# The first key weights move to ScalarE's DMA queue, and all three chunks of the first context to SyncE's

## The edit

ScalarE's queue issues `raw_first` instead of chunk 1 of the first context. SyncE's queue issues the three chunks in order and then goes on with K1, as before. What waits for each transfer, and the work of every engine, are the same.

```diff
-                for c in (0, 2):
+                for c in range(SC):
                     sp.dma_start(ctx_in[0][:, c, :], io["ctx0"][c]).then_inc(chunk_loaded[c], 16)
-                sp.dma_start(raw_first[:], io["first"]).then_inc(kv_in["K0"], 16)
                 load_kv("K1")
                 load_kv("VL")
@@
-                act.dma_start(ctx_in[0][:, 1, :], io["ctx0"][1]).then_inc(chunk_loaded[1], 16)
+                act.dma_start(raw_first[:], io["first"]).then_inc(kv_in["K0"], 16)
                 act.wait_ge(exp_loaded, 1)
                 nc.scalar.activation(idle[:], idle[:], ACT.Exp).then_inc(exp_loaded, 1)
```

## The computation

```python
def attention(x, context):
    lat = layernorm(x_normalised, ln_l_w, ln_l_b)
    ctx = layernorm(context, ln_c_w, ln_c_b)
    q = lat @ Wq
    k, v = split(ctx @ Wkv)
    attn = softmax(clip(q @ k.T * 64 ** -0.5, -11, 11))
    return (attn @ v) @ Wo + bo

def ffn(x):
    h = silu((x @ w1_w.T) * w1_s) * ((x @ w2_w.T) * w2_s)
    h = gelu((h @ h1_w.T) * h1_s)
    h = gelu((h @ h2_w.T) * h2_s)
    return (h @ w3_w.T) * w3_s

x = x + attention(layernorm(x), ctx_1024)
return x + ffn(layernorm(x))
```

## Where the time went without the edit

| what | value |
|---|---|
| median of 3 runs | 230.05 us (229.97 to 230.29) |
| profiled execution | 229.4 us |
| its span on the slowest core (core 6) | 227.6 us |
| spans of the 8 cores | 226.4 to 227.6 us |
| TensorE busy | 220.8 us, 97% |
| VectorE busy | 169.2 us, 74% |
| ScalarE busy | 110.1 us, 48% |
| chain that ended last | PE 89%, DVE 7%, DMA 1%, issue 1% |
| granted clock, mean of a core | 0.995 to 1.000 |

### Profiler output for the unedited kernel

The page is one execution under the profiler, slowest core; times in us unless marked ns, Lnnn a source line. Parts: engine busy times, 40 slices in busy tenths (PEclk is TensorE's granted clock), DMA queues, the critical chain, the costliest instruction groups (busy, mean ns, idle before and its releaser), DMA issues.

```text
span 227.6 us, 5299 instructions; the slowest of 8 cores (226.4 to 227.6 us)
## 1 busy us (share of the span) xinstructions
PE 220.8 (97%) x2172; PEld 202.0 (89%) x2172; DVE 169.2 (74%) x357; ACT 110.1 (48%) x197; POOL 15.4 (7%) x50
## 2 busy tenths in 40 slices
PE   7899999999999999999999999999999999999992
PEld 7788999898899898998988997999999989999992
DVE  2998999999948999949999379956999923332334
ACT  2578687644524636488486696219642221222100
POOL 3000600000820022000000000000000000000000
PEclk9999999999999999999999999999999999999999
DMA  5999867787738777777767300699300000000003
GB/s 117 253 343 306 263 145 150 146 158 150 147 101 251 210 226 230 222 176 165 167 157 164 72 4 0 169 286 336 138 0 0 0 3 0 0 0 3 0 0 86
DMA packets 13097, 30.40 MB, mean 134 GB/s; under 512 B 1424, under 2 KB 2960, under 8 KB 12816
## 3 DMA queue, kind: packets, MB, share of 16 engines
q1 hardware_dynamic: 12672, 29.68, 50.2%
q10 hardware_dynamic: 400, 0.36, 0.5%
HBM read 29.58 MB, written 11.99 MB: 183 GB/s over the span
## 4 chain that ended last, share of the span: by engine, by line
PE 89%; DVE 7%; DMA 1%; issue 1%; ACT 0%; DVEq 0%; ACTq 0%
PE banks L624 35%; PE banks L840 28%; PE banks L708 9%; PE banks L739 8%; PE banks L906 3%; DMA ctx_in<-in_ctx_dram 1%; PE banks L632 1%; PE banks L726 1%; DVE wkv_lo L1355 1%; DVE x_n L1213 1%; DVE x_stats L1201 1%; PE banks L758 1%; PE banks L749 1%; PE banks L781 0%; DVE stats L1152 0%
## 5 line engine op out<-in xcount | busy, mean ns | idle before, releaser
L1137 ACT ACTIVATE full<-banks,smalls 128x448 f32<-128x448 f32 x16 | 10.0, 635 | 39.3 <-PE banks L840 39.3
L1032 ACT ACTIVATE probs<-banks 128x672 f32<-128x672 f32 x32 | 20.9, 733 | 11.1 <-PE banks L708 11.1
L840 PE MATMUL banks<-b_lo,h 128*128 128x448 f32 x64 | 23.4, 365 | 0.0
L840 PE MATMUL banks<-b_hi,h 128*128 128x448 f32 x64 | 23.4, 365 | 0.0
L840 PE MATMUL banks<-a_hi,ff_early 128*128 128x448 f32 x64 | 23.3, 364 | 0.0
L987 ACT COPY keys<-banks 128x375 f32<-128x375 f32 x32 | 15.1, 474 | 16.9 <-PE banks L624 16.8
L840 PE MATMUL banks<-a_lo,ff_early 128*128 128x448 f32 x64 | 23.2, 362 | 0.0
L1252 DVE RECIPROCAL oT<-banks 128x448 f32<-128x448 f32 (+1 forms) x8 | 22.2, 2772 | 1.3 <-PE banks L726 1.3
L708 PE MATMUL banks<-q_full,keys 64*64 64x112 f32 x768 | 21.9, 260 | 0.3 <-issue 0.3
L708 PEld LDWEIGHTS banks<-q_full,keys 64*64 64x64 f32 x768 | 19.1, 133 | 2.7 <-issue 1.3
L991 ACT COPY v<-banks 128x512 f32<-128x512 f32 x24 | 14.1, 588 | 13.8 <-PE banks L624 13.8
(11 more groups left out here) (176 smaller groups left out, 490.4 us busy)
## 6 DMA issues: line engine op xcount, KB each, us to landing
ff_copy<-in_ff_dram SPq DMA_DIRECT2D x44, 256.0 KB, 5.1
ff_early<-ff_copy SPq DMA_DIRECT2D x12, 512.0 KB, 4.7
h<-ff_copy SPq DMA_DIRECT2D x8, 512.0 KB, 10.4
ctx_in<-in_ctx_dram SPq DMA_DIRECT2D x3, 384.0 KB, 14.5
raw_q<-in_wq_dram SPq DMA_DIRECT2D x4, 256.0 KB, 9.2
raw_o<-in_wo_dram SPq DMA_DIRECT2D x1, 1024.0 KB, 13.8
w<-ff_copy SPq DMA_DIRECT2D x1, 1024.0 KB, 15.4
raw_kv_K<-in_wkv_K_dram SPq DMA_DIRECT2D x3, 256.0 KB, 9.1
```

The costliest lines, as they stand in the source:

```text
L840: made = nc.tensor.matmul(ps[:, cols], w_of(w[:, k, m * P:(m + 1) * P]), x_of(part[i][:, k, cols]), start=first and i == 0, stop=last and ...
L1032: nc.scalar.activation(probs[:, g % PROBS].rearrange("p h c n -> p h (c n)"), banks[0:SP_, first:first + 2, 0:SC * NQ], ACT.Exp).then_inc( ...
L1137: nc.scalar.activation(full[:, m % 2, :], bank((name, m))[:, 0:ROWS], ACT.Gelu, scale=s[:, m:m + 1]).then_inc(act_emptied, 1)
```

## Forecast, written ahead of the run

From about 12 us TensorE was taken to set the time, with one serial VectorE chain ahead of it passing any delay to the end; 230.05 + 0.45 us for the context's delay gave 230.5 us, range 229.8 to 231.1 us.

## Timing with the edit

Change in run time: +0.92%.

The changed kernel takes 1.0092 times the time of the kernel before (95% interval 1.0068 to 1.0116), about 2.1 us on 229.9 us. Its undisturbed runs lie between 230.94 and 233.01 us, those of before between 229.50 and 230.29 us; runs in which a die kept a lower clock are left out on both sides. The profiled execution took 231.56 us (before 229.4), and the span of its slowest core 229.6 us (before 227.6).

The account below looks back on a forecast made before the run.

Parts of the forecast that it names:

- the early weights buy nothing on the slowest core: Core 6, VectorE: no gap from statistics at 4.16 us to low part at 8.39 us, so earlier weights give nothing.
- a delay on VectorE's chain goes to the end in full: VectorE's serial chain ahead of TensorE's part: whatever delays or frees it moves the end by as much.
- both prices on the context: First context's chunks: chunk 2 issued about 0.45 us later, and 276 KB of weights sharing the DMA engines with them.
- the later place in the queue: SyncE's queue: chunk 2 is issued one place later, about 0.45 us.
- the sharing of the DMA engines: Weights, 276 KB issued 0.9 us earlier, share engines with the chunks: a loss of 0 to 1.1 us.
- the core that had waited 0.27 us for its weights: Core 2, VectorE before the low part: 0.27 us of idleness is all the change can free; it does not set the time.
- the size of the delay of the last chunk: Last context chunk, ahead of VectorE's statistics: 0.45 us taken as estimate, between losses of 0 and 1.1 us.
- the rate of 335 GB/s: Weights interleaved at the fast rate cost 0.8 us; last chunk lands near 4.9 us, when VectorE wants it, loss 0.
- the slow case: Weights at the slow rate (60 to 200 GB/s) take about 2 us; last chunk lands near 6 us, loss 1.1 us.

Follow-up runs that it names:

- the weights' half alone: Against the kernel before: ScalarE issues chunk 1, then the first key weights; SyncE issues chunks 0 and 2. Ratio 1.0142, +3.3 us.

## Afterwards

### Why the prediction was wrong

**The main cause.** The change put the load of the first key weights on ScalarE's DMA queue, and all three chunks of the first context on SyncE's. The last of the chunks became usable later on every core, because 276 KB of weights were in flight beside the chunks and, for the smaller part, because chunk 2 is issued one place later; VectorE's serial chain gets past the statistics only when the last chunk is there. On the slowest core the third statistics, those of the last chunk, started at 6.83 us, the low part of the first weights at 10.41 us in place of 8.39 us, and the span grew by the same 2.0 us. With the weights' move alone, chunk 2 in its old place, the kernel was 3.3 us slower (ratio 1.0142); with the chunk's move alone, the weights behind the chunks on the same queue, 0.6 us (1.0025); with 256 KB of a later context in the weights' place 2.3 us (1.0100).

**What the prediction had right.** It said that the early weights buy nothing on the slowest core, and they didn't: they could be cast at 5.41 us and were needed from 10.41 us on. It said that a delay on VectorE's chain goes to the end in full, and 2.02 us in the chain became 2.0 us of span. It named both prices on the context, the later place in the queue and the sharing of the DMA engines, and no gain came from the core that had waited 0.27 us for its weights; that core lost 2.19 us. (Other cores had waited too, core 5 the longest with 0.58 us; it lost 1.48 us.) The forecast of 230.5 us was still too low: 229.9 us times the measured ratio is 232.0 us, above its range of 229.8 to 231.1 us.

**The step that failed: the size of the delay of the last chunk.** It was taken as 0.45 us, between a loss of 0 if the weights move at 335 GB/s and 1.1 us if they move at the slower rate seen later. It measured 2.02 us on the slowest core. Two things were wrong in it. (A reading in it was off as well, without effect: it has SyncE's issues of the three chunks end at 1.66 us, where two have ended by 1.62 us and the third starts at 1.66 us; the shift of 0.45 us for chunk 2 is right.)

First, it asked when the chunks' and the weights' bytes together have moved. On the slowest core after the change the weights had all moved by 4.24 us, and 355 of the chunks' 384 packets by 5.0 us, near the 4.9 us that the prediction has for the rate of 335 GB/s; yet the last chunk was usable only at 6.8 us, as its last eight packets went one after another from 5.91 to 6.44 us. The mean rate does not price such a tail. The Trainium skill, "DMA: Bandwidth & Descriptors", section "Why a DMA increments its semaphore by 16 and not by 1", says that the participating engines finish independently and that only the full count means that all data landed; the trace agrees, with 5.15 us from issue to landing for chunk 2, against 3.1 to 3.4 us for the chunks of that core before. In the change 57 of the 3,072 chunk packets took over 300 ns, where 13 did before and 46 ns is usual. That such stalls make up the tail is likely but not shown for all of it, since cores without a single one were late as well.

Second, it reckoned on one core, the slowest before, and the time is that of the slowest after. The delay differs between cores. The start of the normalisation went from a median of 6.8 to 8.8 us, its latest from 7.42 to 9.44 us, and core 0 took the place of core 6, which by itself lost 1.37 us (7.42 to 8.79 us), already above the 1.1 us of the slow case.

**The order of the two prices.** The prediction named the third place in SyncE's queue first, at 0.45 us of issue; alone it cost 0.6 us. The sharing is the larger: with the chunks in the same three places, 0, 138 and 276 KB beside them cost 0.6, 1.1 and 2.1 us. A second queue in itself is not the cause: the kernel before has chunk 1 on it. With the weights on ScalarE's queue but issued only when chunk 0 had landed, the third statistics started at 4.97 to 5.67 us, about as with nothing on that queue (4.8 to 5.4 us). The Trainium skill, "DMA: Bandwidth & Descriptors", section "Issuing engines are not separate DMA queues", says that DMAs of all issuing engines run on the same 16 engines and interleave; the trace agrees: on the slowest core after the change the packets of the weights moved from 1.98 to 4.24 us, among those of the chunks (1.76 to 6.44 us), and the loss is about the same with context on the other queue as with weights, 2.3 and 2.1 us.

### What to carry to other kernels

At the start of a kernel, find the transfer that the first serial chain waits for, and keep everything that isn't needed with it behind it; a free queue is a way for other bytes to get beside it, not a way around it. It served best for a piece of the urgent load itself: with chunk 1 on it the kernel was 0.6 us faster than with all three chunks and the weights on one queue. When such a move is priced, take the time to landing of the last piece on the worst core, not bytes over the mean rate. Holding a transfer back too long costs more still: issued at 3.25 us behind the other loads, the weights were usable at 12.19 us on the slowest core, and that kernel was the slowest of all (ratio 1.0218).

### What the runs showed of the hardware that was not expected

A DMA written behind an activation on ScalarE did not wait for it. With the load of the weights moved behind ScalarE's first Exp, it was issued at 0.91 us, while the table load for the activation ran from 0.75 to 2.03 us and the activation itself came at 2.05 us. With a wait on chunk 0's semaphore ahead of it, it was issued at 3.25 us.

A late start can cost more than its own length, by TensorE's clock. With the weights waiting for chunk 0, TensorE of the slowest core stood idle for 4.46 us up to its first product of the weights:

```profile
14.27 0.65 PE L667 MATMUL banks<-ctxT_hi,wkv_hi 128*128 128x376 f32 x1 [4.46 <-DVE ctxT_hi L1189]
```

From there its matmuls of this shape took 0.52 us each until about 19.4 us, and 0.33 to 0.34 us after. The same core by stages (stage; busy us and instructions of each engine; granted clock; DMA share; GB/s):

```profile
0.00:8.00 8.00, 5.86 (x32) 5.67 (x32) 3.57 (x21) 1.49 (x2) 1.72 (x15) 1.00 0.40 129
8.00:16.00 8.00, 3.48 (x18) 3.09 (x19) 3.70 (x8) 2.98 (x5) 0.22 (x1) 0.79 1.02 333
16.00:24.00 8.00, 8.00 (x34) 7.45 (x33) 7.25 (x26) 4.16 (x11) 0.13 (x1) 0.78 0.99 310
```

The granted clock falls to 0.79 and 0.78 in two stages, so part of each was spent at 1.2 GHz in place of 2.4. Its chain was 4.45 us late (12.84 against 8.39 us) and its span 5.9 us longer (233.5 against 227.6 us). The other cores of this kernel show the price beside each other: core 3, at a mean clock of 1.000, has its low part 2.77 us later than before and its span 2.5 us longer; cores 0, 1 and 2, at 0.991 to 0.992, have it 2.53 to 2.55 us later and their spans 3.9 to 4.7 us longer.

The stage from 8 to 16 us, of the slowest core with the weights' half alone and then of that of the change:

```profile
8.00:16.00 8.00, 5.36 (x27) 5.25 (x27) 7.00 (x24) 3.59 (x8) 0.17 (x1) 0.79 1.02 300
8.00:16.00 8.00, 5.93 (x34) 4.88 (x35) 7.44 (x21) 4.17 (x9) 0.00 (x0) 1.00 1.02 308
```

So the 3.3 us of the first hold some of this, and so do the 2.3 us with context in the weights' place, whose slowest core also has 0.79 there. In the profiled run of the change the clock is 1.00 in this stage and the next, so its 2.0 us owe nothing to it; in its longest run, 233.01 us, the slowest core has a mean clock of 0.990, so in some executions the same may add to the loss.
